# Masks and totals over all partitions, weights in another order through two buffers, transfers held back in turn

**Profile.** How to read it: one execution, slowest core, us unless ns; L and a number is a source line. 1 busy time by engine, 2 the same in 40 slices (tenths; PEclk the granted TensorE clock), 3 DMA queues, 4 the chain that set the end, 5 groups by cost and what they waited for, 6 DMA issues and landing times.

```text
span 350.7 us, 6321 instructions; the slowest of 8 cores (343.7 to 350.7 us)
## 1 busy us (share of the span) xinstructions
PE 308.4 (88%) x1779; PEld 272.6 (78%) x1779; DVE 231.3 (66%) x502; ACT 173.7 (50%) x325; POOL 87.8 (25%) x86
## 2 busy tenths in 40 slices
PE   5287999289999999989999999999999997999732
PEld 5175986189888899888888889988888887888731
DVE  1478578223699945589934687488866969885253
ACT  0667549113477845167822572477665328363200
POOL 0538097334330001233424030340000304400000
PEclk9676999769999999999999999999999999899555
DMA  6820011120220000002021200112001001100000
GB/s 127 278 62 10 23 33 54 36 60 32 62 63 28 2 1 3 16 16 60 32 62 39 53 0 25 30 40 61 3 0 31 4 27 35 30 3 1 15 0 15
DMA packets 10474, 12.87 MB, mean 37 GB/s; under 512 B 824, under 2 KB 7880, under 8 KB 10440
## 3 DMA queue, kind: packets, MB, share of 16 engines
q1 hardware_dynamic: 10168, 12.21, 12.1%
q10 hardware_dynamic: 272, 0.26, 0.3%
HBM read 12.21 MB, written 0.26 MB: 36 GB/s over the span
## 4 chain that ended last, share of the span: by engine, by line
PE 74%; DMA 7%; POOL 6%; issue 4%; DVE 4%; ACT 2%; SPq 0%; DVEq 0%; POOLq 0%; ACTq 0%
PE product L495 29%; PE score L495 24%; PE shared L495 14%; DMA raw<-w_v 3%; PE score L575 2%; DMA raw<-w_q 2%; DMA logits<-w_q 2%; POOL h_lo L475 1%; DVE y L994 1%; PE max_rows L594 1%; PE shared L583 1%; POOL h_hi L473 1%; POOL wo_lo L438 1%; ACT logits L709 1%; POOL wv_lo L438 1%
## 5 line engine op out<-in xcount | busy, mean ns | idle before, releaser
L781 ACT ACTIVATE logits<-score 128x512 f32<-128x512 f32 (+1 forms) x72 | 40.9, 573 | 65.5 <-DVE largest L950 54.2
L495 PE MATMUL score<-u_hi,ht_hi 128*128 128x512 f32 (+3 forms) x192 | 68.8, 358 | 1.1 <-ACT logits L781 0.7
L495 PE MATMUL product<-p_hi,h_hi 128*128 128x512 f32 (+3 forms) x192 | 66.8, 348 | 0.4 <-DVE c_lo L852 0.4
L495 PE MATMUL score<-u_lo,ht_hi 128*128 128x512 f32 (+3 forms) x192 | 65.8, 343 | 0.0
L495 PE MATMUL score<-u_hi,ht_lo 128*128 128x512 f32 (+3 forms) x192 | 65.6, 343 | 0.0
L495 PE MATMUL product<-p_lo,h_hi 128*128 128x512 f32 (+3 forms) x192 | 65.6, 342 | 0.0
L495 PE MATMUL product<-p_hi,h_lo 128*128 128x512 f32 (+3 forms) x192 | 65.6, 343 | 0.0
L969 DVE TENSOR_TENSOR p_lo<-logits,p_hi 128x512 fp32r<-128x512 f32 (+1 forms) x72 | 53.4, 753 | 14.1 <-ACT p_hi L792 14.0
L950 DVE TENSOR_TENSOR largest<-score,largest 128x512 f32<-128x512 f32 (+7 forms) x88 | 45.7, 519 | 24.5 <-PE score L575 11.6
L792 ACT ACTIVATE p_hi<-logits 128x512 fp32r<-128x512 f32 (+1 forms) x72 | 42.6, 602 | 16.0 <-PE product L495 15.3
L785 ACT ACTIVATE logits<-logits 128x512 f32<-128x512 f32 (+1 forms) x72 | 42.0, 602 | 14.5 <-DVE logits L964 14.1
(11 more groups left out here) (125 smaller groups left out, 492.1 us busy)
## 6 DMA issues: line engine op xcount, KB each, us to landing
logits<-x SPq DMA_DIRECT2D x4, 512.0 KB, 8.3
raw<-w_o SPq DMA_DIRECT2D x8, 256.0 KB
raw<-w_q SPq DMA_DIRECT2D x6, 256.0 KB
raw<-w_k_t SPq DMA_DIRECT2D x6, 256.0 KB
base<-w_v SPq DMA_DIRECT2D x4, 256.0 KB, 3.6
raw<-w_v SPq DMA_DIRECT2D x4, 256.0 KB
raw<-w_v SPq DMA_DIRECT2D x4, 254.0 KB
logits<-w_q SPq DMA_DIRECT2D x2, 256.0 KB, 6.7
```

The costliest lines, as they stand in the source:

```text
L495: mm = pe.matmul(dst, lhs[a], rhs[b], start=start and i == 0, stop=stop and i == 2)
L781: act.activation(logit_cols(v, f), score_bank(v, f)[:, 0:fill_width(v, f)], ACT.Copy).then_inc(copied, 1)
```

**Old kernel.**

| | us or share |
|---|---|
| median of three runs | 354.45 |
| profiled execution, its own time | 352.26 |
| its span, slowest core (all: 343.7 to 350.7) | 350.7 |
| TensorE matmul busy | 308.4 (88%) |
| VectorE / ScalarE / GpSimd busy | 231.3 (66%) / 173.7 (50%) / 87.8 (25%) |
| chain that ended last: TensorE, DMA, GpSimd | 74%, 7%, 6% |
| chain: 24 matmuls into shared from 71.11 | 5.46 |
| chain: 24 matmuls into shared from 135.59 | 3.06 |

**Computes.**

```python
# x: (1, 2048, 256) fp32, 16 heads of 128
h = layernorm(x)                                  # (x - mean) / sqrt(var + 1e-5)
q, k, v = h @ w_q + b_q, h @ w_k + b_k, h @ w_v + b_v
logits = q @ k.T / sqrt(128) - 1e10 * (1 - causal_mask)
x = x + (softmax(logits) @ v) @ w_o + b_o
h = layernorm(x)
# blocks of 128: s = max|.| / 448, rounded to fp8 e4m3, times s again
x = x + quant_dequant(h) @ quant_dequant(w_ffn).T
```

**Modification.** The mask's operands and the rows of totals cover all 128 partitions (rows above 16 of the mask compare with 128 and give zero). Quad 1's q and k weights are split before quad 0's v and o, and raw has two buffers. The value bias comes in the place of the last row of w_v, so that a half is one transfer. The first transfers are issued in turn, each wait letting the next ones go. The core's own rows are normalised on VectorE, behind a root that ScalarE takes first; its tables are loaded ahead. At the end the rows are quantised from (y - mean), whose block maximum needs no deviation, and the root goes into the scale alone. The orders of the engines' steps are new.

```diff
-WEIGHTS = [(kind, n, half) for kinds, n in (("qk", 0), ("vo", 0), ("qk", 1), ("qk", 2), ("vo", 1), ("qk", 3), ("vo", 2), ("vo", 3))
+WEIGHTS = [(kind, n, half) for kinds, n in (("qk", 0), ("qk", 1), ("vo", 0), ("qk", 2), ("vo", 1), ("qk", 3), ("vo", 2), ("vo", 3))
...
-PE_ORDER = ("oqqxxuuuuxxSSxxSSSxxStSSSmSSSSSVSqqSSSVuuVuuVtSmSSSSVStrSSVSSSSSVVmVVVVVVVVVVSSaaSSprSVtpVpmVVVpqqVu"
+PE_ORDER = ("oqquxxuuuxxqSSSxxSqSSxxtSSmSSuuSSSSSSSSVVuuVtSmVVSSSSrVtSSVVVVVVmVSSSSSSVVVVVSSraaSSSppVtVmpVVVpqqVu"
...
-ACT_ORDER = ("GdGGhGodqhqdxxuduuhuxxhdxCCxhCxCCxCCCCEEHCHCECHCEHCEHCqqCCCuuuuCEEHHCEEHCHCsccCEEHCCCHEECCECEEHEECHE"
+ACT_ORDER = ("dGGoGGqdquhdxdxuuhuxxdjqhChCCxCxqCxxCCCEEHCHCEHECHCEHCCCCuCCuuuCEEHHcEsHcCEEHCCCHEEHEECCHHEHEEHEHHEH"
...
-POOL_ORDER = ("WWWWhbWhWhWhWWWWWWWWWWWWWWWWWWWWWWWWW")
+POOL_ORDER = ("WWWWhWWbhWWhWWhWWWWWWWWWWWWWWWWWWWWWW")
...
-        raw = sb("raw", [P, COLS])
+        raw = sb("raw", [P, RAWS, COLS])
...
-        keys_masked = sb("keys_masked", [STEP, P], F32R)
+        keys_masked = sb("keys_masked", [P, P], F32R)
...
-        ident_step = sb("ident_step", [STEP, STEP], F32R)
+        ident_step = sb("ident_step", [P, STEP], F32R)
...
             sp.dma_start(y[:, :, :], x_own.rearrange("(n p) d -> p n d", p=P)).then_inc(own_loaded, 16)
+            load_first(0)
+            load_first(1)
+            sp.wait_ge(own_loaded, 16)
             sp.dma_start(column[:, :], columns).then_inc(column_loaded, 16)
...
+            load_first(2)
+            load_first(3)
+            sp.wait_ge(first_loaded[0], 16)
             load_rows(0)
...
+            sp.wait_ge(first_loaded[2], 16)
             load_rows(1)
...
+            sp.wait_ge(x_loaded[0], 16)
             load_rows(2)
             load_rows(3)
...
-                if k > 0:
-                    sp.wait_ge(weight_split, FIRST_WEIGHTS + k)
+                if k >= RAWS:
+                    sp.wait_ge(weight_split, FIRST_WEIGHTS + k - RAWS + 1)
...
-                    eye = ident_step[:, :].unsqueeze(1).broadcast_to([STEP, cols, STEP])
+                    eye = ident_step[:, :].unsqueeze(1).broadcast_to([P, cols, STEP])
                     mm = pe.matmul(dst, keys_masked[:, :], eye, start=False, stop=True)
...
-                last = slice(P - P // QUAD, P)
                 for e in range(QUAD):
-                    mm = pe.transpose(bank[:, e * P // QUAD:(e + 1) * P // QUAD], sum_row[last, e * P:(e + 1) * P], ident[last, last])
+                    mm = pe.transpose(bank[:, e * P:(e + 1) * P], sum_row[:, e * P:(e + 1) * P], ident[:, :])
...
+                if k == 0:
+                    link(dve.reciprocal(rstd, std))
...
+                    for i in range(HALVES):
+                        ins = dve.tensor_scalar(own_rows[:, i, :], y[:, i, :], moments[:, i, 0:1], rstd[:, i:i + 1], ALU.subtract, ALU.mult)
+                    ins.then_inc(h_done, 1)
+                    return
...
+                elif k == 2:
+                    ins = dve.tensor_scalar(rows, y[:, r, :], moments[:, r, 0:1], None, ALU.subtract)
+                elif k == 3:
+                    ins = dve.tensor_reduce(largest_, blocks, AX.X, ALU.max, apply_absolute_value=True)
+                elif k == 4:
+                    ins = dve.reciprocal(inv, largest_)
+                elif k == 5:
+                    for b in range(DC):
+                        ins = dve.tensor_scalar(blocks[:, b, :], blocks[:, b, :], inv[:, b:b + 1], FP8_MAX, ALU.mult, ALU.mult)
...
+            def root_step(r, k):
...
+                    dve.wait_ge(row_step[r], 4)
+                    ins = dve.tensor_scalar(scale_, largest_, newton, rstd, ALU.mult, ALU.mult)
+                ins.then_inc(root_steps[r], 1)
```

More of the change, by code:

```diff
@@ L38 @@
 PARTS = 5
+RAWS = 2
 SUM_ROW = DM - 1
@@ L86 @@
 FP8_STEPS = 8
-NORM_STEPS = 8
+ROW_STEPS = 9
+ROOT_STEPS = 5
 KEYED = [(n, c, p) for n in range(QUADS) for p in range(2) for c in range(DC)]
-WEIGHTS = [(kind, n, half) for kinds, n in (("qk", 0), ("vo", 0), ("qk", 1), ("qk", 2), ("vo", 1), ("qk", 3), ("vo", 2), ("vo", 3))
+WEIGHTS = [(kind, n, half) for kinds, n in (("qk", 0), ("qk", 1), ("vo", 0), ("qk", 2), ("vo", 1), ("qk", 3), ("vo", 2), ("vo", 3))
            for kind in kinds for half in range(2)]
@@ L99 @@
             "V": ALL_FILLS, "r": ALL_UNITS, "a": ALL_PAIRS, "p": PROJECTED, "w": [("weight",)], "z": ROW_TILES, "f": ROW_TILES}
-ACT_KINDS = {"d": [(k,) for k in range(GROUPS + 1)], "G": WEIGHTS[:FIRST_WEIGHTS], "h": [(k,) for k in range(GROUPS + 1)],
+ACT_KINDS = {"d": [(k,) for k in range(GROUPS + 1)], "G": WEIGHTS[:FIRST_WEIGHTS], "h": [(g,) for g in range(GROUPS)],
              "o": [("own",)], "x": ALL_GROUPS, "q": ALL_PAIRS, "u": KEYED, "s": ALL_UNITS, "C": ALL_FILLS, "E": ALL_FILLS, "H": ALL_FILLS,
              "c": [(v, c) for v in range(UNITS) for c in range(DC)], "a": ALL_PAIRS, "w": [("weight",)], "D": ROW_TILES, "z": ROW_TILES,
-             "k": [("root",)], "F": [("load",)]}
+             "k": [("root",)], "j": [("exponential",)], "F": [("load",)]}
 DVE_KINDS = {"n": [(k,) for k in range(GROUPS + 1)], "l": [(k,) for k in range(GROUPS + 1)], "o": [("own",)], "x": ALL_GROUPS,
@@ L108 @@
              "a": ALL_PAIRS, "p": PROJECTED, "e": [(k,) for k in range(FP8_STEPS + 1)], "y": [("mask",)], "w": [("weight",)],
-             "Z": [(r, k) for r in range(HALVES) for k in range(NORM_STEPS + FP8_STEPS)], "f": ROW_TILES}
+             "Z": [(r, k) for r in range(HALVES) for k in range(ROW_STEPS)],
+             "R": [(r, k) for r in range(HALVES) for k in range(ROOT_STEPS)], "f": ROW_TILES}
 POOL_KINDS = {"W": WEIGHTS, "h": [(g,) for g in range(GROUPS)], "b": [("residual",)]}
-PE_ORDER = ("oqqxxuuuuxxSSxxSSSxxStSSSmSSSSSVSqqSSSVuuVuuVtSmSSSSVStrSSVSSSSSVVmVVVVVVVVVVSSaaSSprSVtpVpmVVVpqqVu"
-            "VuVuVuVrVSSSSSSSStVVVVVSSmVVSrSaSaSSppSppSqqSVuuVtuVmuVVSSSrVSVVSSVtSSSmVVVVVVVVVSSrSaaSSSSSSVtpVmVV"
-            "VpppVarVVVppVVVVVVVVVzwrfappzf")
@@ L124 @@
-POOL_ORDER = ("WWWWhbWhWhWhWWWWWWWWWWWWWWWWWWWWWWWWW")
+PE_ORDER = ("oqquxxuuuxxqSSSxxSqSSxxtSSmSSuuSSSSSSSSVVuuVtSmVVSSSSrVtSSVVVVVVmVSSSSSSVVVVVSSraaSSSppVtVmpVVVpqqVu"
+            "VrVuVVVVVuuVVSSSSSStSSSSmVVVSrSSSaaSppSppSqqSVuuVtuVumVVSrSSSSVVVtVVVVVVVmVSSSSSVVSSrSSSSaaSSVtVmpVV"
+            "VpppVarVVVpVpVVVVVwVVVzrfappzf")
+ACT_ORDER = ("dGGoGGqdquhdxdxuuhuxxdjqhChCCxCxqCxxCCCEEHCHCEHECHCEHCCCCuCCuuuCEEHHcEsHcCEEHCCCHEEHEECCHHEHEEHEHHEH"
+             "EECECECCCCHHHHcHscCCaaCCCEEHHEHsccEqHqEHuEEHHEEHHuEEHHEEHHuuCCCCCCCCCCEEHHEsHccCEEHCHCCaaCCCqqCuuuuE"
+             "HEsHEcCHcECHEHCCCEHEEHHEEHHEHEHEHEEHHEECHECCCCHsHccFCCCCCCaaCCEEHHEHsccEHEHEaHEEHHEEHEHHEEHkHDwsccza"
+             "Dz")
@@ new lines @@
+DVE_ORDER = ("nlonqlnnqulyuuxxnuxxlMlMMMMqMMxMxqxMtMxMBBMBMLLBMLMBLMLMMMMMMMMuuuutMBBBBBLBcMMBMcMMMMrBBLtLMLMLLBLB"
+             "BLLBLLBLBLBMBMBMMMMLLLLcLMcMMraaMMMMMpptBBpBLLBLpccBqLqLuBBBBBLLBBLLBruLLLLuuMMMMMMMMMtMMMMBBBBBLLMc"
+             "cMrLMLLMaaMMppMMppMMqMquutuBuBBLBMLBcMMcLMMLMMMLBrBBBLBtLLBLLBLBLLBBBBBMLLMLMMMLLMccMrMeMeeeMMeeMMee"
+             "aeMMMatBBpBLLBLpccppBLBBLBaLrBBBLLpLpLZBZBZLZLZZZLZRZwRRRRccrfappZZZRZRZRZRZRZZf")
+POOL_ORDER = ("WWWWhWWbhWWhWWhWWWWWWWWWWWWWWWWWWWWWW")
@@ L146, with attention_ffn @@
 assert [s for s in ACT_STEPS if s in SPLIT_NO] == list(SPLIT_NO)
-def attention_ffn(nc, x, x_own, columns, key_no, w_q, w_k_t, w_v, b_v, w_o, b_o, w_ffn, out):
+def attention_ffn(nc, x, x_own, columns, key_no, w_q, w_k_t, w_v, w_v_last, w_o, b_o, w_ffn, out):
     with ExitStack() as ctx:
@@ L198, in attention_ffn @@
         eps_col = sb("eps_col", [P, 1])
-        unused_root = sb("unused_root", [P, 1])
-        ident_step = sb("ident_step", [STEP, STEP], F32R)
+        unused = sb("unused", [P, 1])
+        ident_step = sb("ident_step", [P, STEP], F32R)
         column = sb("column", [P, HEADS + 1])
@@ L245, in attention_ffn @@
         first_loaded = [sem(f"first_loaded{k}") for k in range(FIRST_WEIGHTS)]
-        raw_loaded = sem("raw_loaded")
+        raw_loaded = [sem(f"raw_loaded{i}") for i in range(RAWS)]
         weight_hi_done = sem("weight_hi_done")
@@ L285, in attention_ffn @@
         row_step = [sem(f"row_step{r}") for r in range(HALVES)]
+        root_steps = [sem(f"root_steps{r}") for r in range(HALVES)]
         end_std_done = sem("end_std_done")
@@ L319, in head_part @@
             return part_[:, :, p * P:(p + 1) * P]
-        def raws_loaded(k):
-            return 16 * sum(2 if WEIGHTS[i][0] == "v" and WEIGHTS[i][2] else 1 for i in range(FIRST_WEIGHTS, k + 1))
         def pieces(n, p):
@@ L388, in load_half @@
             def load_half(dst, w, n, half):
-                if w is w_v and half == DC - 1:
-                    sp.dma_start(dst[P - 1:P, :], b_v[:, n * COLS:(n + 1) * COLS]).then_inc(raw_loaded, 16)
-                    return sp.dma_start(dst[0:P - 1, :], w[P:SUM_ROW, n * COLS:(n + 1) * COLS])
                 if w in (w_q, w_v):
@@ L396, in load_half, with load_first @@
```

(114 more changed lines are left out.)

23 lines of the change are left out of this document (2 added, 21 removed).

**Forecast.** The prediction took TensorE, busy 88% of the span, to bound the kernel. Masks 10, weights 9, start 3 and end 1 us sum to 23, plus 1 or 2 for totals and overlap: 354.45 - 24.5, about 330 us, range 320 to 341.

**After the run.** The kernel after takes 318.55 us, the median of four runs (317.44 to 321.12), against 353.84 us for four runs of the kernel before. The profiled execution took 317.44 us and its slowest core spans 315.9 us, against 350.7 us.

What follows compares the result with a forecast made beforehand.

Steps and rivals of the forecast that it cites:

- the two largest terms: The forecast's gains at the 40 masks, 10 us, and from quad 1's earlier q and k weights, 9 us.
- Masks: Around 40 mask products on TensorE: 128 rows instead of 16 saves about 0.24 us each; 10 us, up to 13.
- Quad 1's weights: TensorE's 7.9 us wait for wq_lo of quad 1 goes, with most of 2.4 us of low clock: 9 us.
- the second buffer: Two buffers, with quad 1's q and k ahead of v and o, remove the wq_lo wait; within the 9 us.
- Start: First transposes' 6.8 us wait for own rows: TensorE's work comes 3 to 5 us earlier, of which 3 us survives.
- w_q loaded without company: At the start, together with root first and rows written by VectorE, brings TensorE's work forward by 3 to 5 us.
- End: TensorE's 7.9 us wait for the quantised rows: root and refinement leave that chain but are woven into it; 1 us.
- the totals: Rows of totals, 32 before, put on 128 rows: gain 1 us at most.
- TensorE's three largest waits: Waits of 7.9 us for quad 1's wq_lo, 6.8 for the own rows and 7.9 for the quantised rows.
- the 1.5 us set aside for totals and overlap: Allowance added to the 23 us sum, given as 1 or 2 us, making 24.5.
- The slower ending that was feared: Late keys' rows starve TensorE in the first 50 us, clock falls, masks' gaps are other waits: about 358 us; slower 0.02.

**Why the prediction was right in its main terms and too small in the sum.**

The forecast was 330 us in a range of 320 to 341, and the measured time is 318.55 us, so the whole range lay above it. The direction was right, and the two largest terms were right in their mechanism and 1.5 and 1.2 us short. The step that failed is the sum, which stopped too early: it put the middle of the kernel (4.6 us) and the spread of the cores (2.1) at nothing, and the end at 1 us where 3.9 came. **The main cause of the outcome** is what was named first: the mask products on 16 rows broke TensorE's stream 40 times, and the query weights of quad 1 (the second group of four heads) came too late. With these two alone put right in the kernel before, it took 331.33 us against 351.77; with the mask's operands alone on 128 rows 342.0 us, with the order of the weights alone changed 340.68 us. That is some 60% of the gain; the rest came with the new orders of steps, the start, and the end.

- **Masks, said to give 10 us, up to 13.** They gave back 11.5 us (mean of cores). With only the mask changed, the distances around one fall from 0.20 and 0.26 us to 0.11 and 0.14, in the old order of steps: a price of the row count, as forecast, and no wait that the new order removed. The Trainium skill, page "TensorEngine Tiling (Array Packing)", section "Key Properties", says that changing the tiling mode drains TensorE. The trace fits that, with 11.5 us over 40 masks, some 0.3 us for each, if a product on 16 rows counts as another mode; no row shows the mode itself.
- **Quad 1's weights, said to give 9 us.** They gave 10.2 between 44 and 85 us. With the order alone changed, the wait of 7.92 us was gone and the 24 products behind it followed each other every 0.12 us. The forecast counted the second buffer in, but the one buffer of the kernel before did it as well.
- **Start, said to give 3 us.** It gave 3.1 up to 44 us, from three reasons of which one isn't borne out. The own rows' transposes begin at 9.0 us instead of 14.1 (means), and what shows in the rows is the root taken first: it ran at 10.56 us behind the copy of w_q on the slowest core before, and at 5.30 on the slowest core after. The step that fails is that w_q loaded without company brings the work forward. With all transfers let go at once the kernel took 318.67 us, ScalarE's first copy of w_q began at 7.0 us (mean of cores) against 6.4, and the transposes at 9.0 as well.
- **End, said to give 1 us.** It gave 3.9 (mean of cores). This term was mis-sized twice. The chain from the statistics of the last rows to their transposes falls from 6.40 us (338.50 to 344.90) to 4.69 (305.37 to 310.06), on the slowest cores:

```profile
338.50 0.43 DVE L1047 BATCH_NORM_STATS2 logits<-y 128x6 f32<-128x256 f32 x1
344.90 0.66 PE L670 MATMUL score<-ident,logits 128*128 128x128 f32 x2 [7.89 <-DVE logits L1015]
```

```profile
305.37 0.43 DVE L1064 BATCH_NORM_STATS2 logits<-y 128x6 f32<-128x256 f32 x1
310.06 0.66 PE L678 MATMUL score<-ident,logits 128*128 128x128 f32 x2 [6.18 <-DVE logits L1082]
```

  The other part was not in the forecast at all: the clock ahead of the end. The 24 last value products took 3.3 to 4.9 us on six of the eight cores before and take 2.6 us on all eight after. With the totals on 32 rows again, seven cores fell back to 3.3 to 4.8 us and the kernel took 321.06 us, where one with the totals on 128 rows took 318.67 on the same chip. So the totals, said to bring 1 us at most, bring 2.4: about 0.1 us at each of the first seven units, and the most by way of the clock at the end.
- **What the sum left out: the middle.** Between 85 us and the last attention product the losses outside the masks fall from 6.0 to 1.4 us. With mask and weights changed but the old orders of steps they stayed at 5.4, and with the new orders and the totals on 32 rows they were 1.9. So it is most likely the new orders of steps; this is by elimination, as no run has them alone. TensorE's waits for y fall from 2.4 to 0.8 us (means; 3.4 to 0.8 on the slowest cores), and the clock, low for 3.0 us of this stretch before (mean), is never low there after. These two account for about 3 us of the 4.6; where the rest went stays open. The forecast read TensorE's three largest waits and took the smaller ones as given.
- **What the sum left out: the spread of the cores.** The time is that of the slowest core, which stood 3.2 us above the mean before and 1.1 us after, in one execution each. The low clock at the end, which hit some cores and not others, was probably part of that spread: both cores over 350 us had it, the two without it took 345.7 and 346.4, though one at 343.7 had it too.

The shortfalls add up: 1.5 on masks, 1.2 on weights, 2.9 at the end, 4.6 in the middle and 2.1 of spread, 12.3 us, less the 1.5 us set aside for totals and overlap. That is 10.8 of the 11.4 us between forecast and result. The slower ending that was feared, the keys' rows late and TensorE starved, did not happen: TensorE waits 3.0 us for the keys' first rows, and the masks' gaps were real.

**What to carry to other kernels.**

A matmul on fewer rows than its neighbours isn't cheap because it is small: look at the distances to the product ahead and behind, multiply by the count, and try it with its operands filled up with zeros if they are longer than between its neighbours. A saving that lies ahead of a wait on other engines goes into that wait, so remove the wait too, or count only the savings behind it. Sum TensorE's small waits as well as the three large ones when a change rewrites the order of steps, look at every core and not only the slowest, and don't credit waits put between transfers before they have been left out once.

**What the runs showed of the hardware that I had not expected.**

**Half a microsecond can go with the lower clock, on some cores and not on others.** With the totals on 32 rows, two gaps of 0.96 and 1.02 us stood ahead of the last value products, and the clock fell to 1.2 GHz before or during these 24 products on seven cores of eight; with the totals on 128 rows and gaps of 0.83 and 0.66 us it stayed at 2.4 GHz on eight. It isn't a fixed line. Over all profiled executions, each time on eight cores, the five kernels with 32-row totals idle some 2.0 us there (1.7 to 2.1) and lose the clock on 30 cores of 40; two cores of the kernel before kept it behind the same two gaps. The three with 128-row totals idle 1.5 or 1.6 us and lose it on 1 core of 24, which took 4.85 us for products on which the others took 2.6. Whether the idle time or the narrow transposes between the gaps weigh more, no run separates. The Trainium skill, page "TensorE: Matmul & The Clock Gate", section "What's actually happening", says that the gate follows how busy TensorE has been recently; these counts agree.

**VectorE's smallest instructions can be held up while GpSimd works.** VectorE's timeline in the kernel after on core 3, then GpSimd's there:

```profile
6.24 0.16 DVE L895 SCALAR_TENSOR_TENSOR logits<-logits 128x2 f32<-128x2 f32 x1
6.51 1.06 DVE L896 TENSOR_SCALAR logits<-logits 128x2 f32<-128x2 f32 x1
7.67 1.11 DVE L897 TENSOR_TENSOR logits<-logits 128x2 f32<-128x2 f32 x1
```

```profile
6.27 2.49 POOL L460 TENSOR_TENSOR wq_lo<-logits,wq_hi 128x512 fp32r<-128x512 f32 x2 [4.37 <-ACT wq_hi L725]
```

And VectorE's and then GpSimd's on core 5 of the same execution:

```profile
6.42 0.17 DVE L896 TENSOR_SCALAR logits<-logits 128x2 f32<-128x2 f32 x1
6.69 0.16 DVE L897 TENSOR_TENSOR logits<-logits 128x2 f32<-128x2 f32 x1
```

```profile
8.26 2.49 POOL L460 TENSOR_TENSOR wq_lo<-logits,wq_hi 128x512 fp32r<-128x512 f32 x2 [6.36 <-ACT wq_hi L725]
```

Two instructions on two columns take 1.06 and 1.11 us on core 3, where GpSimd has just begun a split, and 0.17 and 0.16 on core 5, where it begins later. Over the four profiled kernels with this start, one or both are so long on 13 cores of 32, each time while a split ran, and on no core where it began later. It costs the own rows: in the kernel after the four cores that have it start their transposes at 9.7 to 9.9 us, the other four, where w_q came later, at 7.8 to 8.9. So w_q's earlier arrival is in part paid for there.

In the kernel before, instructions as small took 0.15 to 0.17 us beside the same split on all eight cores. On core 4, VectorE's and then GpSimd's:

```profile
11.28 0.17 DVE L886 TENSOR_TENSOR max_rows<-max_rows,logits 128x2 f32<-128x2 f32 x1
11.83 0.17 DVE L888 TENSOR_SCALAR max_rows<-max_rows 128x2 f32<-128x2 f32 x1
```

```profile
10.80 2.49 POOL L452 TENSOR_TENSOR wq_lo<-logits,wq_hi 128x512 fp32r<-128x512 f32 x2 [8.90 <-ACT wq_hi L717]
```

One difference can be read off: there the steps kept their working value in max_rows, which lies in PSUM, and in the kernel after all their operands lie in SBUF. Whether that decides it was not tried and stays open.
